# Half channel groups in turn on VectorE, with sums, outputs and expert work moved to other steps, in a bidirectional Mamba and MoE layer

### Which function is being tuned?

```python
def mamba(x, in_w, conv_w, conv_b, x_w, dt_w, dt_b, A_log, Dp, out_w):
    xi, z = jnp.split(x @ in_w.T, 2, axis=-1)
    xi = jax.nn.silu(causal_conv(xi, conv_w) + conv_b)          # 4 taps per channel
    dt, Bm, Cm = jnp.split(xi @ x_w.T, [DT_RANK, DT_RANK + D_STATE], axis=-1)
    delta = jax.nn.softplus(dt @ dt_w.T + dt_b)
    A = -jnp.exp(A_log)
    def step(h, inp):
        d_t, B_t, C_t, u_t = inp
        h = h * jnp.exp(d_t[..., None] * A) + (d_t * u_t)[..., None] * B_t[:, None, :]
        return (h, jnp.einsum('bdn,bn->bd', h, C_t))
    y = scan(step) + xi * Dp
    return (y * jax.nn.silu(z)) @ out_w.T

xn = _layernorm(x)
attn = concat([mamba(ln(xn), f...), mamba(ln(xn)[:, ::-1], b...)[:, ::-1]]) @ combine_w.T + combine_b + xn
ffn = down[e] @ (silu(gate[e] @ xn) * (up[e] @ xn))             # e = argmax of the router's logits
return x + attn + ffn
```

### What was edited?

Each group's product and scan on VectorE are cut into two halves of 1024 elements: product of half 0, product of half 1, scan of half 0, scan of half 1. The PSUM slot of du moves from 0 or 4 to 2 or 4, and the semaphores count by half. On TensorE the first sum of a pair of groups goes from step 7 to 8 and stands right behind the spread, the second from step 8 to 9; dt's projections, the gate matmuls and the turn of x have other places. On ScalarE the table of activation functions is loaded only when another one is held; the unit's Silu comes ahead of the decays; keep_z, the output's copy and the logits' copies come behind the experts' copies; the copy of y goes from step 5 to 6 of 8. On GpSimd the second half's delta and du go from step -7 to -6, and the gate with z comes behind the experts' product. Expert tiles start 2 steps later, gathers 2 steps earlier and 5 steps apart instead of 6, the output's residual and last matmuls change steps by one, and one more half group (41) is multiplied by C on VectorE.

```diff
 SILU_SET, EXP_SET = "silu_and_others", "natural_log_exp_and_others"
-C_ON_DVE = (LAST - 5, LAST - 3, LAST - 1)
+C_ON_DVE = (41,) + (LAST - 5, LAST - 3, LAST - 1)
...
 
-    return 3 * c + (-3, 0, 1, 2, 3, 4, 5)[part]
+    return 3 * c + (-3, 0, 2, 2, 3, 4, 5)[part]
 
 
...
 R0 = ln_step(NB - 1, 6) + 1
-F0 = R0 + 24
-G0 = F0 + 7 * NTILE // 2 + 17
+F0 = R0 + 26
+G0 = F0 + 7 * NTILE // 2 + 13
 
 
...
 def gather_step(b):
-    return G0 + 6 * GATHER_ORDER.index(b)
+    return G0 + 5 * GATHER_ORDER.index(b)
 
 
...
     if b < NB - 1:
-        return s0 + NSTEP + (11, 11, 12, 12, 10, 13, 14, 12)[k]
+        return s0 + NSTEP + (11, 12, 12, 12, 10, 13, 14, 11)[k]
     return s0 + (16, 16, 17, NSTEP + 6, 16, NSTEP + 6, NSTEP + 6, 17)[k]
 
...
                 for c in range(NB):
-                    if R0 + 2 + 5 * c // 2 == m:
+                    if R0 + 2 + 20 * c // 8 == m:
                         e.wait_ge(out_xn, 16 * (c + 1))
                         if c >= 2:
...
                     e.wait_ge(dve_scan, 2 * (J * v + j - 1))
-                e.matmul(in_b[:, R * (j % 2), :], spread(j), du[:, du_slot(v, j // 4), :],
+                e.matmul(in_b[:, 2 + 2 * (j % 2), :], spread(j), du[:, du_slot(v, j // 4), :],
                          start=True, stop=True).then_inc(pe_du, 1)
 
...
                     spread_du(v, k // 2)
+                if m >= 8 and m - 8 < LAST and (m - 8) % 4 == 0:
+                    u2, s2 = divmod(m - 8, NSTEP)
...
                                      start=True, stop=True)
                     if n < NTILE:
                         i.then_inc(pe_up, 1)
-                if m >= 7 and m - 7 < LAST and (m - 7) % 4 == 0:
-                    u2, s2 = divmod(m - 7, NSTEP)
-                    sum_states(u2, s2 // 4, 0)
-                if m >= 8 and m - 8 < LAST and (m - 8) % 4 == 0:
-                    u2, s2 = divmod(m - 8, NSTEP)
-                    sum_states(u2, s2 // 4, 1)
+                for v in fronts(m, -10):
+                    dt_proj(v, 0)
+                for v in fronts(m, -9):
+                    dt_proj(v, 1)
                 for c in norms(m, 4):
                     turn_xn(c)
-                for b in turns(m, -18):
-                    turn_x(b)
                 if m == 0:
                     z_proj(0, 0)
...
                     in_proj(v, 1, 1)
+                if m >= 9 and m - 9 < LAST and (m - 9) % 4 == 0:
+                    u2, s2 = divmod(m - 9, NSTEP)
...
                     z_proj(v, 1)
+                for n in tiles_at(m, 8):
+                    w = n % NW
...
+                    e.wait_ge(in_expert[w], 16 * (n // NW + 1))
+                    for c in range(NCH):
+                        i = e.matmul(M[:, c * P:(c + 1) * P], gu_w[:, w, 0, c * P:(c + 1) * P], xsT[:, n % 2, :],
+                                     start=True, stop=True)
+                    i.then_inc(pe_gate, 1)
+                    if n + 1 < NTILE:
+                        e.wait_ge(in_xs[(n + 1) % 2], 16 * ((n + 1) // 2 + 1))
+                        e.transpose(M[:, IFP:IFP + P], xs[:, (n + 1) % 2, :], ident).then_inc(pe_xs, 1)
                 for b in range(NB):
                     if out_step(b, 4) == m:
                         bias_mm(b)
                         residual_mm(b)
+                for b in range(NB):
                     if b >= NB - LATE and out_step(b, 7) == m:
                         experts_mm(b)
                     for q in range(4):
...
-                    if n:
-                        e.wait_ge(act_up, n)
-                    if n >= 3:
-                        e.wait_ge(act_ys, n - 2)
...
 
 
...
                     e.wait_ge(dve_const, 4)
-                if m >= 2 * NA and m % 2 == 0:
-                    e.wait_ge(dve_scan, m - 2 * NA + 2)
+                if m >= 2 * NA:
+                    e.wait_ge(dve_scan, m - 2 * NA + 1)
                 src = delta_rep[:, q % NP, jj, 1:L] if d == 0 else delta_rep[:, q % NP, jj, 0:L - 1]
...
+
+            def table(name):
+
+                if held[-1:] != [name]:
+                    e.preload_act_table_set(name)
+                    held.append(name)
+
+            table(EXP_SET)
             inverse_root(0, 1)
-            e.preload_act_table_set(SILU_SET)
+            table(SILU_SET)
...
+                for v in fronts(m, -6):
+                    keep_z(v, 1)
+                for v in fronts(m, -12):
+                    keep_xi(v, 1)
...
-                    if n in gate_next and ((m + 11) % NSTEP or gates_at(m - 1, 9)):
-                        e.preload_act_table_set(SILU_SET)
                     e.wait_ge(pe_gate, n + 1)
                     e.wait_ge(pe_xs, min(n + 2, NTILE))
                     if n >= 3:
                         e.wait_ge(pe_down, n - 2)
-                    if n in gate_next:
+                    if n % 2 or n == NTILE - 1:
+                        table(SILU_SET)
                         e.activation(th_f[:, n % 3, :], M[:, 0:IFP], ACT.Silu).then_inc(act_gate, 1)
                     else:
                         e.copy(th_f[:, n % 3, :], M[:, 0:IFP]).then_inc(act_gate, 1)
...
-                    if n in gate_next and not silu_next:
-                        e.preload_act_table_set(EXP_SET)
-                for v in silu_next:
-                    if v < UNITS:
-                        keep_xi(v, 1)
-                    if gate_next:
+                if m == R0 - 1:
+                    e.wait_ge(act_logits, NB)
+                    e.copy(M[:, 0:256], logits[:, :, :].rearrange("p k e -> p (k e)")).then_inc(act_route, 1)
+                    e.copy(M[:, 256:512].rearrange("p (k e) -> p k e", e=E),
+                           cst[:, C_IOTA:C_IOTA + E].unsqueeze(1).broadcast_to([P, NBLK, E])).then_inc(act_route, 1)
+                for v in range(1, UNITS + 1):
+                    if front_step(v, -12) == m:
+                        table(SILU_SET)
                         silu(v)
-                        e.preload_act_table_set(EXP_SET)
-                if m % 8 == 5 and 0 <= m // 8 - 1 < 2 * UNITS - 1:
+                if m % 8 == 6 and 0 <= m // 8 - 1 < 2 * UNITS - 1:
                     next_y(m // 8 - 1)
                 if m + LEAD < LAST:
+                    table(EXP_SET)
                     decay(m + LEAD)
                 for v in fronts(m, -9):
+                    table(EXP_SET)
                     softplus(v, 0)
                 for v in fronts(m, -8):
+                    table(EXP_SET)
                     softplus(v, 1)
-                for v in silu_next:
-                    if not gate_next:
-                        e.preload_act_table_set(SILU_SET)
-                        silu(v)
-                        if not gates_at(m + 1, 9):
-                            e.preload_act_table_set(EXP_SET)
                 for c in norms(m, 1):
                     norm_one(c)
...
+                odd = s // 2 % 2
                 e.wait_ge(pe_du, J * u + s // 2 + 1)
                 if s == 0:
                     e.wait_ge(in_bc[u % 2], 32 * (u // 2 + 1))
-                if m:
-                    e.wait_ge(dve_scan, m)
-                if s // 2 % 2 == 0:
-                    to, by = in_b[:, 0:R, :][:, ::-1, :], B_rep[:, u % 2, :, :][:, ::-1, :]
+                if m >= 2:
+                    e.wait_ge(dve_scan, m - 1)
+                if s % 2 == 0:
+                    to, by = in_b[:, 0:RH, :], B_rep[:, u % 2, 0:RH, :]
+                elif odd:
+                    to, by = in_b[:, 3:5, :], B_rep[:, u % 2, RH:R, :]
                 else:
-                    to, by = in_b[:, 1:R + 1, :], B_rep[:, u % 2, :, :]
-                e.tensor_tensor(to, in_b[:, R * (s // 2 % 2), :].unsqueeze(1).broadcast_to([P, R, L]), by,
-                                ALU.mult).then_inc(dve_mult, 2)
-
-            def scan(m, first, n):
-
-                d = (m // NSTEP) % 2
+                    to, by = in_b[:, 2:4, :][:, ::-1, :], B_rep[:, u % 2, RH:R, :][:, ::-1, :]
+                e.tensor_tensor(to, in_b[:, 2 + 2 * odd, :].unsqueeze(1).broadcast_to([P, RH, L]), by,
+                                ALU.mult).then_inc(dve_mult, 1)
+
+            def scan(m):
+                u, s = divmod(m, NSTEP)
+                half, odd = s % 2, s // 2 % 2
                 if m >= NH:
-                    e.wait_ge(pe_y, (m + 1 - NH) // 4 + 1)
+                    e.wait_ge(pe_y, (m - NH) // 4 + 1)
                 if m == 0:
                     e.wait_ge(dve_wout, 1)
-                e.wait_ge(act_decay, m + 2)
-                e.wait_ge(dve_mult, m + 2)
-                to = hs[:, m % NH:m % NH + 2, :].rearrange("p a c -> p (a c)")[:, first:first + n]
-                low = m // 2 % 2
-                b = in_b[:, low:low + R, :].rearrange("p r t -> p (r t)")[:, first:first + n]
-                a = dA[:, m // 2 % NA, :]
-                done = n // (RH * L)
-                if d == 0:
```

(94 more changed lines are left out.)

### Where does the old version spend its time?

How to read it: one execution, slowest core, us unless ns; L and a number is a source line. 1 busy time by engine, 2 the same in 40 slices (tenths; PEclk the granted TensorE clock), 3 DMA queues, 4 the chain that set the end, 5 groups by cost and what they waited for, 6 DMA issues and landing times.

```text
span 1044.3 us, 10069 instructions
## 1 busy us (share of the span) xinstructions
PE 824.9 (79%) x2923; PEld 329.5 (32%) x2923; DVE 899.4 (86%) x366; ACT 699.4 (67%) x1165; POOL 818.6 (78%) x452
## 2 busy tenths in 40 slices
PE   5778767767788788888888997888988887578456
PEld 2323322122233433344333443334343231123012
DVE  4799789986799788988799897996889998998996
ACT  3796844843769578777877778785797757465520
POOL 0277748999998778896697878886788889999993
PEclk9888887879889899999989998998999898799778
DMA  5575252341445317362371635544263433625220
GB/s 184 174 236 131 69 141 54 129 111 52 158 129 173 108 40 223 100 200 73 122 180 56 201 84 162 141 143 101 73 203 83 145 75 104 141 58 147 43 48 11
DMA packets 93992, 125.52 MB, mean 120 GB/s; under 512 B 8041, under 2 KB 65770, under 8 KB 89842
## 3 DMA queue, kind: packets, MB, share of 16 engines
q1 hardware_dynamic: 88464, 120.15, 40.6%
q0 software_dynamic: 4736, 4.20, 2.0%
q10 hardware_dynamic: 738, 0.53, 0.2%
HBM read 77.53 MB, written 14.29 MB: 88 GB/s over the span
## 4 chain that ended last, share of the span: by engine, by line
PE 35%; POOL 28%; ACT 15%; DVE 10%; issue 9%; DMA 2%; SPq 1%; ACTq 0%; DVEq 0%; POOLq 0%
POOL hs L1247 18%; PE y L574 11%; PE front L512 7%; PE in_b L550 5%; ACT dA L860 4%; DVE hs L1051 4%; POOL attn_in L1237 3%; DVE in_b L1031 3%; POOL sorted_tokens L1218 3%; DVE hs L1049 2%; PE moe L716 2%; PE front L543 2%; PE front L607 2%; ACT xn L743 1%; PE moe L645 1%
## 5 line engine op out<-in xcount | busy, mean ns | idle before, releaser
L1247 POOL TENSOR_TENSOR hs<-hs,C_rep 128x1024 f32<-128x1024 f32 x253 | 597.9, 2435 | 183.4 <-DVE hs L1049 108.7
L860 ACT ACTIVATE dA<-delta_rep,A_sb 128x511 f32<-128x511 f32 x512 | 336.2, 716 | 97.5 <-DVE hs L1051 62.8
L1031 DVE TENSOR_TENSOR in_b<-in_b,B_rep 128x2048 f32<-128x2048 f32 x128 | 294.3, 2299 | 100.7 <-PE in_b L550 85.8
L574 PE MATMUL y<-hs,cst 128*32 128x512 f32 x1024 | 276.9, 672 | 36.7 <-POOL hs L1247 36.7
L1049 DVE TENSOR_TENSOR_SCAN hs<-dA,in_b 128x2048 f32<-128x2048 f32 x64 | 282.9, 4420 | 8.4
L1051 DVE TENSOR_TENSOR_SCAN hs<-dA,in_b 128x2048 f32<-128x2048 f32 (+1 forms) x65 | 282.9, 4354 | 8.3
L550 PE MATMUL in_b<-du,cst 128*128 128x512 f32 x256 | 157.3, 701 | 37.2 <-DVE hs L1051 36.0
L512 PE MATMUL front<-xpad,w_in 128*128 128x512 f32 x248 | 125.2, 630 | 12.9 <-ACT xi L791 10.0
L574 PEld LDWEIGHTS y<-hs,cst 128*32 128x32 f32 x1024 | 55.4, 120 | 226.1 <-issue 190.5
L550 PEld LDWEIGHTS in_b<-du,cst 128*128 128x128 f32 x256 | 47.2, 213 | 97.2 <-issue 96.3
L791 ACT ACTIVATE xi<-front,cols 128x512 f32<-128x512 f32 x30 | 20.6, 685 | 84.6 <-PE front L512 84.6
(11 more groups left out here) (136 smaller groups left out, 832.4 us busy)
## 6 DMA issues: line engine op xcount, KB each, us to landing
delta_rep<-tmpA SPq DMA_DIRECT2D x126, 256.0 KB, 4.4
B_rep<-dbc_scratch SPq DMA_DIRECT2D x16, 1024.0 KB, 5.2
C_rep<-dbc_scratch SPq DMA_DIRECT2D x16, 1024.0 KB, 7.5
gu_w<-in_gate_up SPq DMA_DIRECT2D x39, 384.0 KB, 3.4
dn_w<-in_down SPq DMA_DIRECT2D x39, 192.0 KB, 2.5
xs<-sorted_tokens SPq DMA_DIRECT2D x39, 64.0 KB, 3.4
sorted_ffn<-ys SPq DMA_DIRECT2D x39, 64.0 KB, 1.6
sorted_tokens<-up_f SPq DMA_DIRECT2D x9, 256.0 KB, 4.1
```

Of the source, the lines that this page charges most:

```text
L574: i = e.matmul(Y[c * DD:(c + 1) * DD, :], sel, hs[:, (m + 2 * w + rh) % NH, r * L:(r + 1) * L], start=False, stop=(rh == 1 and r == RH - 1 ...
L860: i = e.activation(dA[:, m // 2 % NA, r * L + 1:(r + 1) * L], src, ACT.Exp, scale=A_sb[:, d, 2 * p + jj, r:r + 1])
L1031: e.tensor_tensor(to, in_b[:, R * (s // 2 % 2), :].unsqueeze(1).broadcast_to([P, R, L]), by, ALU.mult).then_inc(dve_mult, 2)
L1247: e.tensor_tensor(hs[:, m % NH, :], hs[:, m % NH, :], C_rep[:, u % 2, RH * rh:RH * rh + RH, :].rearrange("p r t -> p (r t)"), ALU.mult).th ...
```

### How fast was the old version?

| | |
|---|---|
| median of 3 runs | 1045.76 us (1045.69 to 1047.45) |
| profiled execution | 1046.49 us, span of the core 1044.3 us |
| TensorE busy | 824.9 us (79%) |
| VectorE busy | 899.4 us (86%) |
| ScalarE busy | 699.4 us (67%) |
| GpSimd busy | 818.6 us (78%) |
| mean granted TensorE clock | 0.89 of full |
| chain that ended last | PE 35%, POOL 28%, ACT 15%, DVE 10%, issue 9% |

### Faster or slower?

Faster: a run takes 5.0% less time than it did.

The changed kernel takes 995.19 us (median; 993.86 to 996.43) where the one before took 1046.35 us in the same comparison: ratio 0.9503, 95% interval 0.9484 to 0.9522, so 5.0% faster.

A forecast was written before the change was run, and what follows sets the result against it. VectorE was taken to set the pace without holding it, idling mostly for TensorE's late spread of du. Sum: 1046 + 18 (VectorE's floor) - 30 (waits) = 1034 us, range 1010 to 1058.

The forecast's parts named there:

- +18 us on VectorE: VectorE's floor: added work for half scans, half products and one product with C, less removed gaps, raises it by 18 us.
- -30 us of its waits: VectorE's waits for TensorE's spread of du: one to two thirds of 85.8 us expected to be left, taken as -30 us.
- GpSimd gets its first half sooner: GpSimd's feed from VectorE's scans: first half about 2 us sooner, part of the -30 us, no separate size.
- TensorE meets its sums a step later: TensorE's in-order queue: sums waiting for GpSimd's products come a step later, part of the -30 us, no separate size.
- The rival: TensorE's queue: front and expert work waiting for ScalarE stays, waits fall only 10 us, 1054 us; chance of slower 0.30.
- +35 us for halves: VectorE's half scans and half products: 0.27 us more a group, x 128 = 35 us.
- 20 us of gaps: VectorE's gaps behind dependent instructions: about 20 us removed, as product and scan of one half no longer follow directly.
- 3.5 us for one more product with C: VectorE's added product with C: 3.5 us more work.
- Fewer table loads: ScalarE's loads of its function table: fewer of them, changing little at the end.
- The closer gathers: Gathers moved closer together: expected to change little at the end.

### Why the prediction had the direction right and the size wrong

The prediction was 1034 us (1010 to 1058), made of +18 us on VectorE and -30 us of its waits. The kernel took 995 us, a gain of 51 where 12 was forecast. The profiles allow the same sum. VectorE's span is its own time (busy, and idle for no wait that the profile shows) and its waits for others, in us:

| kernel | own time | waits | of them for the spread |
|---|---|---|---|
| before | 932.2 | 112.1 | 85.8 |
| halves in turn alone | 896.1 | 143.3 | 119.6 |
| sums and copy of y a step on, alone | 934.7 | 77.7 | 44.5 |
| all moved steps, whole groups | 932.2 | 76.7 | 41.4 |
| changed | 895.1 | 99.2 | 63.4 |

So VectorE's own time came to -37 us instead of +18, and its waits to -13 (-22 for the spread) instead of -30. The direction came out right though the first term had the wrong sign. The second looks small only because the halves give back some of what the moved steps take away: without the halves the waits fall by 35 us.

**The main cause.** The gain comes mainly from the sums over states and the copy of y coming one step later. With these two alone added to the kernel before, the time fell to 1015 us beside 1050 (ratio 0.9674); with these two alone taken out of the changed kernel, it rose to 0.9992 of before, and nothing was left of the gain. Of the 5.0%, 3.3 come with these two, 0.6 with the other moved steps and 1.1 with the halves on top. TensorE runs the sums and ScalarE the copy, each in program order, and the work for the next unit's front stands behind them. One piece of the chain of waits of the kernel before shows this for the copy (start, duration, instruction; L804 and L807 are Silu, L984 a load of ScalarE's table of functions, L838 the copy of y, L814 the copy of dbc, the projection that holds dt, B and C, L543 dt's projection from it, L716 an expert's, L550 the spread of du, which VectorE's product needs):

```profile
504.41 0.02 ACT xi L804
...
505.37 1.04 ACT zs L807
...
506.43 1.28 ACT L984
...
507.72 0.59 ACT yg L838
...
508.97 1.32 ACT dA L860 x2
510.29 0.48 ACT dbc L814
...
510.81 1.12 PE front L543 x2
511.93 0.87 PE moe L716 x6
512.79 0.13 PE moe L721
512.92 1.71 PE in_b L550 x2
```

VectorE was free at 510.41 and its product began at 514.73: 4.32 us lost. The copy of y and, behind it, the start of the next y take ScalarE from 507.72 to 509.0, ahead of dbc. With y a step later, ScalarE copies dbc first. In the changed kernel, at the same place of another unit:

```profile
597.18 1.33 ACT L862 ACTIVATE dA<-delta_rep,A_sb 128x511 f32<-128x511 f32 x2
598.42 0.56 ACT L816 COPY dbc<-front 40x512 f32<-40x512 f32 x1
598.89 0.58 ACT L840 COPY yg<-y 128x512 f32<-128x512 f32 x1
599.03 0.29 PEld L544 LDWEIGHTS front<-dbc,w_dt 8*128 8x128 f32 x2 [2.14 <-ACT dbc L816]
```

In totals, the rows of the kernel before (L791 takes up the in-projection, L543 is dt's projection, L574 the sums):

```profile
ACT xi L791 <- PE front L512: 84.6, 24, 13.2
PE front L543 <- ACT dbc L814: 42.3, 15, 4.9
PEld y L574 <- POOL hs L1247: 32.7, 27, 5.9
```

And with only the sums and the copy moved (L797 takes up z's projection, L823 reads the first half of dt):

```profile
DVE in_b L1031 <- PE in_b L550: 44.5, 30, 4.0
ACT zs L797 <- PE front L525: 40.5, 25, 3.3
ACT xi L791 <- PE front L512: 36.3, 19, 8.3
PE y L574 <- POOL hs L1247: 49.4, 9, 9.3
PE front L543 <- ACT tmpB L823: 20.1, 11, 3.9
PE front L543 <- ACT dbc L814: 19.3, 12, 3.7
```

For the matmuls the Trainium skill says the same of the queue: "TensorE: Matmul & The Clock Gate", Part 3, "The mechanism", calls them strictly first in, first out. The trace agrees, as every spread here starts behind the matmuls ahead of it in the program.

**The step that failed: what relieves the wait for the spread.** The prediction named the right symptom, VectorE waiting 85.8 us for a spread that stands in TensorE's queue, but gave two causes for the -30 us and no size to either: GpSimd gets its first half sooner, and TensorE meets its sums a step later. The first is worth 6 us: with GpSimd made to wait for both halves the ratio was 0.9561 against 0.9503. The second, with the copy of y, took 41 us off the wait for the spread by itself. It went by the row in which TensorE's matmuls wait at the sums for GpSimd (36.7 us), and that row is no measure of it: with only the sums and the copy moved it rose to 49.4 us and the kernel was 3.3% faster; with only these two taken back from the changed kernel it was 21.9 us and nothing was gained. What fell is ScalarE's wait for the in-projection, 84.6 us before, 36.3 with the sums and copy moved, 50.2 in the changed kernel. Not all of that is saved: the wait for z's projection rose from 1.8 to 40.5 and 28.8 us. TensorE's matmuls wait 19.3 and 17.7 us for dbc instead of 42.3, but 20.1 and 19.4 us for ScalarE to have read the first half of dt, so at dt's projections they still stand 39.6 and 37.3 us where it was 42.4.

**The rival named the place and missed its cure.** It said that TensorE's lateness comes from front work waiting for ScalarE and that this stays. The first half is what the chain above shows. The wait for the spread doesn't stay: it fell to 44.5 us with the sums and the copy moved. Putting only the copy back into the changed kernel cost 2.7%, but part of that is a wait of ScalarE for the later sums (51.2 us, 24.6 in the changed kernel).

**The other step that failed: VectorE's own cost.** The forecast of +18 us was +35 us for halves less 20 us of gaps, with 3.5 us for one more product with C. The durations were right (1218 ns for the half product where 1.22 us was estimated; 2268 ns for the half scan), but busy times of single instructions don't add up when the next one doesn't wait. Where VectorE waits for no other engine, a whole group takes 2.30 + 4.42 + 2 x 0.13 = 6.98 us (6.99 between two starts in the timeline), and two halves in turn take 2 x 1.22 + 2 x 2.27 - 4 x 0.09 = 6.62 us. That would be -47 us over 128 groups; in whole kernels it was -37. The timelines hold only for groups without a wait, and the product waited for the spread 45 times before and 32 times now. The same half instructions in an order in which each scan directly follows its product took 7.08 us a group and 1.4% more time. "VectorE: DVE Perf Modes" in the Trainium skill, section "The DRAIN you can't avoid", reports that eight copies took the same time with a semaphore after each as with one behind the last, and adds that a next instruction that is not held starts earlier. The timelines here show the second, by 0.09 us; and where an instruction waits for the one directly ahead of it, the wait isn't free, as the gap is 0.13 us. The 3.5 us for a product with C were the mean of three, of which one took 8.09 us and the others 1.23 and 1.30; the added one took 1.33 us.

**Why VectorE's saving isn't the main cause.** With the halves alone the kernel took 1041 us, 0.8% less: VectorE's own time fell by 36 us, and its wait for the spread grew by 34 us. On the new steps the halves bring 1.1%, some 11 to 14 us of the 37. So more than half of what VectorE saves is lost to the next limit in either case.

**Small terms.** "Fewer table loads" was misread: the changed kernel has 73, the one before 71. ScalarE's new order is worth about 0.4% (with the old one the ratio was 0.9545, 0.9506 to 0.9584). The closer gathers weren't free: the last unit but one took 69 us (853 to 922) where it took 59 before (910 to 969), and in it GpSimd is busy 64.7 of 69 us (56.1 of 59 before) with 12 gathers of 1.55 us into `attn_in` instead of 6. TensorE's granted clock there is 0.82 against 0.95, so the gathers need not be all of it. The units before it had gained, and the last one takes 3 us less, so it stays small. This was read from the traces and not tried by itself.

**What stays open.** That the step of the sums and the copy carries the gain is shown; by which way the early sums make the in-projection so late is not. The waits of the sums themselves don't show it, and in the runs with early sums VectorE's stalls stand behind several different neighbours in TensorE's queue. How the gain divides between sums and copy is open too, as each put back alone brings a new wait. What remains between the sums and the copy alone (0.9674) and all moved steps with whole groups (0.9612) was not divided further: ScalarE's order, TensorE's order, the expert tiles and the gathers share it.

### What carries over to other kernels?

When an engine runs a fixed program order, a wait is best judged by what stands behind it in the queue, not by its own row: find an instruction that is placed as soon as its data could be ready, though nobody needs its result yet, and try it one step later, together with what reads it. Before counting what a faster engine saves, look at who releases it; here 36 us saved on VectorE turned into 8 us while its feeder was late. To hide the gap between dependent instructions, cut the pair in two and run both first halves before the second ones; cutting without that order gained nothing.

### What did the runs show of the hardware?

- Two VectorE instructions that don't wait for each other overlap by 0.09 us by the profile (two products of 1218 ns span 2.34 us, two scans of 2268 ns span 4.45 or 4.46 us). Where one waits for the one directly ahead of it, the gap is 0.13 us. The turn is thus worth 0.22 us for each pair that it parts.
- VectorE's product with C from SBUF, 1024 elements, takes 1.23 us where GpSimd multiplies nothing, as long as the product out of PSUM (1218 ns); GpSimd takes 2416 ns for the same. One that begins while GpSimd's products run ends 1.1 us after the last of an unbroken row of them: at 1026.88 us behind 1025.80 in the kernel before (8.09 us long), at 968.77 behind 967.69 in the changed one (6.20 us). Means of 3540 and 2532 ns come from these.
- A wait in TensorE's queue can cost more than its length. The timeline of TensorE in the kernel before, behind a wait of 3.93 us for dbc:

```profile
632.64 2.07 PE L543 MATMUL front<-dbc,w_dt 8*128 8x512 f32 x2 [3.93 <-ACT dbc L814]
634.64 1.65 PE L716 MATMUL moe<-xsT,gu_w 128*128 128x128 f32 x6
```

At 510.81 and 511.93 of the chain above the same two pieces took 1.12 and 0.87 us, also behind a wait for dbc (3.38 us). The granted clock makes the difference: it was 0.50, the level of 1.2 GHz, from 633 to 639 us, and 1.00, that of 2.4 GHz, at 511 to 512 us. There it fell behind the two pieces, to 0.50 from 513 to 516 us, so the spread's two matmuls at 512.74 took 1.90 us where those at 502.33 took 1.13.
